# Moving the low parts of the MLP's tiles to VectorE, and reordering loads and roots

### Which function is being tuned?

```python
xn = _layernorm(x)                                   # no affine part
# attention, one head, D = 128
qkv = xn @ Wqkv + bqkv
q, k, v = split(qkv)
attn = softmax(q @ k.T * D**-0.5)
s = (attn @ v) @ Wo + bo
# gated MLP with ternary weights, FF = 1792
gate_w = gate_t * gate_s[:, None]; up_w = up_t * up_s[:, None]; down_w = down_t * down_s[:, None]
hidden = silu(xn @ gate_w.T) * (xn @ up_w.T)
g = silu(hidden @ down_w.T)
return x + s * g
```

### What does the change do?

The low parts of `hidden` are taken by VectorE instead of GpSimd in the batches from the second on: chunk 0's directly behind `gate_chunk(b, 0)`, chunk 1's ahead of the last low part of the probabilities, those of the chunks 2 to 12 behind the gate chunk that follows each, and chunk 13's ahead of `finish_group`. GpSimd keeps them in the first batch. GpSimd issues the weights of chunks 4 and 5 (`load_gate_up(2)`) as soon as `wo` has landed, and each later pair one chunk earlier. SyncE's loads of the third batch's x, and of the residual behind them, wait until the weights of chunks 6 and 7 have landed. The variance and the Newton steps of the second batch's layernorm move from ahead of the first batch's `gate_chunk(0, 4)` to behind `gate_chunk(0, 5)`.

```diff
--- before.py
+++ after.py
@@ -298,6 +298,8 @@
             load_x(1)
             sp.dma_start(bo_row[:], bo.to_broadcast([P, H])).then_inc(rows_loaded, 16)
             sp.dma_start(half_down_s[:], down_s.to_broadcast([P, H])).then_inc(rows_loaded, 16)
+
+            sp.wait_ge(gu_loaded[3], 32)
             load_x(2)
             for b in range(B):
                 load_x_out(b)
@@ -357,13 +359,16 @@
                 pool.dma_start(gate_w[:, :, cols], gate_rows[:, :, cols]).then_inc(first_gate_loaded[c], 16)
                 pool.dma_start(up_w[:, :, cols], up_rows[:, :, cols]).then_inc(first_up_loaded[c], 16)
             load_gate_up(1)
+            pool.wait_ge(wo_loaded, 16)
+            load_gate_up(2)
             for b in range(B):
                 for c in range(FC):
-                    take_hidden_lo(b, c)
+                    if b == 0:
+                        take_hidden_lo(b, c)
                     if b == 0 and c == 3:
                         take_qkv_lo(0, range(0, 2))
-                    if b == 0 and c + 2 < WP:
-                        load_gate_up(c + 2)
+                    if b == 0 and c + 3 < WP:
+                        load_gate_up(c + 3)
                     if b == 0 and c == 6:
                         take_rows_lo(1, range(0, HT))
                     if b == 0 and c == 7:
@@ -772,6 +777,11 @@
                 dve.wait_ge(step, 2)
                 nc.vector.tensor_scalar(scale, inverse, W_SCALE, None, ALU.mult).then_inc(step, 1)
 
+            def take_hidden_lo(b, c):
+                dve.wait_ge(hi_made, b * FC + (c + 1))
+                nc.vector.tensor_tensor(hid_lo[:, c, :], hidden[:, c % 2, :], hid_hi[:, c, :],
+                                        ALU.subtract).then_inc(lo_made, 1)
+
             first_stats(0)
             first_stats(1)
             first_variance(0)
@@ -844,8 +854,6 @@
             take_qkv_hi(0, 0)
             take_qkv_hi(0, 1)
             layernorm_stats(1)
-            layernorm_variance(1)
-            layernorm_newton(1)
             gate_chunk(0, 4)
             dve.wait_ge(norm_step, NORM_STEPS + 2)
             row_maximum(0, 0)
@@ -859,6 +867,8 @@
             invert_sum(0, 0)
             scale_probs(0, 0)
             gate_chunk(0, 5)
+            layernorm_variance(1)
+            layernorm_newton(1)
             take_probs_lo(0, 0)
             invert_sum(0, 1)
             scale_probs(0, 1)
@@ -897,6 +907,7 @@
 
             for b in range(1, B):
                 gate_chunk(b, 0)
+                take_hidden_lo(b, 0)
                 row_maximum(b, 0)
                 negate_maximum(b, 0)
                 row_maximum(b, 1)
@@ -917,9 +928,12 @@
                 invert_sum(b, 3)
                 take_probs_lo(b, 2)
                 scale_probs(b, 3)
+                take_hidden_lo(b, 1)
                 take_probs_lo(b, 3)
                 for c in range(2, FC):
                     gate_chunk(b, c)
+                    if c >= 3:
+                        take_hidden_lo(b, c - 1)
                     if c == 5:
                         split_o(b)
                     if c == 6:
@@ -938,6 +952,7 @@
                             layernorm_newton(b + 2)
                 if b + 2 < B:
                     layernorm_apply(b + 2)
+                take_hidden_lo(b, FC - 1)
                 finish_group(b)
 
         @block.tensor
```

### What did one profiled run look like?

How to read it: one execution, slowest core, us unless ns; L and a number is a source line. 1 busy time by engine, 2 the same in 40 slices (tenths; PEclk the granted TensorE clock), 3 DMA queues, 4 the chain that set the end, 5 groups by cost and what they waited for, 6 DMA issues and landing times.

```text
span 370.5 us, 5457 instructions
## 1 busy us (share of the span) xinstructions
PE 364.1 (98%) x2108; PEld 191.0 (52%) x2108; DVE 216.4 (58%) x455; ACT 138.1 (37%) x241; POOL 121.2 (33%) x115
## 2 busy tenths in 40 slices
PE   8998999999999999999999999999999999999996
PEld 8843464464474444644456444464447444444445
DVE  6678877667566654377657655334256665443336
ACT  2563755324116443333212744333211654334101
POOL 6058449728001235332600234333200123433100
PEclk9999999999999999999999999999999999999999
DMA  8999967920114443000003443000001440000011
GB/s 158 256 301 203 122 100 107 181 27 1 39 67 137 99 99 129 0 3 0 28 30 127 103 100 70 2 1 2 0 30 71 141 97 5 2 0 1 2 57 57
DMA packets 55641, 27.37 MB, mean 74 GB/s; under 512 B 41408, under 2 KB 49600, under 8 KB 55616
## 3 DMA queue, kind: packets, MB, share of 16 engines
q1 hardware_dynamic: 39504, 21.51, 21.7%
q0 software_dynamic: 15680, 5.51, 13.1%
q10 hardware_dynamic: 432, 0.02, 0.1%
HBM read 20.99 MB, written 4.19 MB: 68 GB/s over the span
## 4 chain that ended last, share of the span: by engine, by line
PE 90%; DMA 6%; POOL 1%; ACT 1%; DVE 0%; issue 0%; SPq 0%; DVEq 0%
PE psum L947 54%; PE psum L1092 26%; DMA up_w<-in_up_t 4%; PE psum L964 3%; DMA wqkv_sb<-in_wqkv 2%; PE psum L969 1%; PE psum L1048 1%; PE psum L1047 1%; PE psum L1036 1%; PE psum L1031 1%; PE psum L1030 1%; PE psum L1050 1%; DMA x_both<-in_x 1%; POOL gate_w L357 0%; POOL hid_lo L351 0%; ACT probs L478 0%
## 5 line engine op out<-in xcount | busy, mean ns | idle before, releaser
L351 POOL TENSOR_TENSOR hid_lo<-hidden,hid_hi 128x512 f16<-128x512 f32 x56 | 65.5, 1169 | 206.5 <-ACT hid_hi L460 206.3
L1092 PE MATMUL psum<-down_w,hid_hi 128*128 128x512 f16 (+2 forms) x336 | 88.8, 308 | 0.0
L1092 PE MATMUL psum<-down_w,hid_lo 128*128 128x512 f16 (+2 forms) x336 | 88.4, 308 | 0.0
L947 PE MATMUL psum<-xn_hi,gate_w 128*128 128x512 f16 x216 | 81.9, 379 | 1.7 <-DMA up_w<-in_up_t 1.7
L947 PE MATMUL psum<-xn_lo,gate_w 128*128 128x512 f16 x216 | 81.9, 379 | 0.0
L947 PE MATMUL psum<-xn_lo,up_w 128*128 128x512 f16 x216 | 81.9, 379 | 0.0
L947 PE MATMUL psum<-xn_hi,up_w 128*128 128x512 f16 x216 | 81.9, 379 | 0.0
L460 ACT ACTIVATE hid_hi<-hidden 128x512 f16<-128x512 f32 x56 | 35.2, 628 | 92.0 <-DVE hidden L737 92.0
L731 DVE SCALAR_TENSOR_TENSOR gate_act<-gate_act,psum 128x512 f32<-128x512 f32 x56 | 38.4, 685 | 51.3 <-ACT gate_act L455 51.1
L737 DVE SCALAR_TENSOR_TENSOR hidden<-gate_act,hid_scale,psum 128x512 f32<-128x512 f32 x56 | 41.9, 748 | 10.7 <-PE psum L947 9.5
L455 ACT ACTIVATE gate_act<-psum,tanh_scale 128x512 f32<-128x512 f32 x56 | 38.0, 679 | 24.6 <-PE psum L947 24.6
(11 more groups left out here) (136 smaller groups left out, 404.6 us busy)
## 6 DMA issues: line engine op xcount, KB each, us to landing
x_both<-in_x SPq DMA_DIRECT2D x16, 256.0 KB, 4.2
x_out<-in_x SPq DMA_DIRECT2D x16, 256.0 KB, 4.1
out<-x_out SPq DMA_DIRECT2D x12, 256.0 KB, 2.0
down_w<-in_down_t POOLq DMA_DIRECT2D x4, 448.0 KB, 8.4
gate_w<-in_gate_t POOLq DMA_DIRECT2D x6, 256.0 KB, 6.0
up_w<-in_up_t POOLq DMA_DIRECT2D x6, 256.0 KB, 7.5
wqkv_sb<-in_wqkv SPq DMA_DIRECT2D x2, 384.0 KB, 5.0
out<-x_out SPq DMA_DIRECT2D x4, 128.0 KB, 1.7
```

The lines of the kernel that those rows point to most:

```text
L351: nc.gpsimd.tensor_tensor(hid_lo[:, c, :], hidden[:, c % 2, :], hid_hi[:, c, :], ALU.subtract).then_inc(lo_made, 1)
L947: last = nc.tensor.matmul(out, stationary, moving, start=(n == 0), stop=(n == len(terms) - 1))
L1092: last = nc.tensor.matmul(down_bank(n, lo, hi), half[:, c, bass.ts(t, P)], down_w[:, c, lo:hi], start=(c == 0 and half is hid_hi), stop=(c ...
```

### What were the times without the change?

| | |
|---|---|
| median of 3 runs | 373.12 us (372.99 to 374.02) |
| the profiled execution | 372.34 us |
| its span, first to last instruction | 370.5 us |
| mean granted TensorE clock | 0.999 of full speed |
| PE busy | 364.1 us (98% of the span), 2108 matmuls |
| DVE busy | 216.4 us (58%), 455 instructions |
| ACT busy | 138.1 us (37%), 241 |
| POOL busy | 121.2 us (33%), 115 |
| `hid_lo` on POOL (L351) | 56 of them, 65.5 us, 1169 ns each |

### What did the forecast say?

The prediction took TensorE to bound the kernel, so only its waits move the time: 373.1 - 1.7 (weights' wait ended) + 3.4 (three added waits) = 374.8 us, range 372.4 to 376.3.

### Faster or slower?

Slower: a run takes 1.5% more time than it did.

| | before | changed |
|---|---|---|
| median | 372.99 us (5 runs) | 378.86 us (5 runs, 378.25 to 379.20) |
| ratio | | 1.0152, 95% interval 1.0130 to 1.0174 |
| profiled execution, its span | 372.34 us, 370.5 us | 378.86 us, 376.9 us |
| granted TensorE clock | 0.999 | 1.000 |

The account below looks back on a forecast made before the run.

Parts of the forecast that it names:

- Three waits of 1.12 us, 3.4 us in all: At chunk 4's gate matmuls in three batches, TensorE waits about 1.12 us each for chunk 2's gate product: +3.4 us.
- The first row maximum: On VectorE, batches from the second on: starts near 115.7 us, not 114.26 us, behind chunk 0's low part: 1.45 us later.
- The slack of TensorE behind the gate product: Chunk 2's gate product ends at 126.11 us, TensorE's chunk 4 starts at 126.44 us: 0.33 us of slack.
- The low part of chunk 1 fits into idle time: On VectorE, it fits into an idle 0.84 us before the last low part of the probabilities.
- Taking the whole wait for the weights as a gain, -1.7 us: TensorE's 1.68 us wait at 32.71 us for weights of chunks 4 and 5 ends, all of it gained: -1.7 us.
- Nothing for the roots: The second batch's roots move by a few us where TensorE has over 1 us in hand; nothing counted.

### Why the direction was right and the size wrong

**The main cause.** The change put the low part of chunk 0, with its wait for ScalarE's high part, ahead of the row maxima in VectorE's list. The softmax chain behind it alternates between VectorE and ScalarE, keeps its length of 11.17 us when it starts later, and ends in the gate product of chunk 2, for which TensorE then waits, once in each of the batches two to four. With the same subtraction behind the first low part of the probabilities, all else as changed, the kernel took 374.62 us against 378.86 us (and 377.89 us in a second session); all three waits were gone from the trace, though VectorE did the same 497 instructions. With all low parts back on GpSimd it took 373.72 us, and the changed kernel 377.89 us on the same chip: 4.17 us for VectorE's low parts, of the 4.63 us by which the changed kernel lies above the kernel before (373.26 us there).

**Three waits of 1.12 us, 3.4 us in all: the mechanism held, the size was low.** The first row maximum was forecast 1.45 us later, and came 1.39 us later (2.05 us behind the start of `hidden`, not 0.66). The slack of TensorE behind the gate product was put at 0.33 us, and was 0.17 us: the forecast counted from 110.04 us, which is the modelled end of the matmul ahead (109.82 + 0.22), while the second batch's first matmul started at 109.88 us and chunk 4's at 126.28 us. TensorE in the kernel before:

```profile
109.82 0.22 PE L1092 MATMUL psum<-down_w,hid_lo 128*128 128x128 f16 x1
109.88 0.38 PE L947 MATMUL psum<-xn_hi,gate_w 128*128 128x512 f16 x1
...
126.28 0.38 PE L947 MATMUL psum<-xn_hi,gate_w 128*128 128x512 f16 x1
```

In the changed kernel another 0.06 us lie between the end of the gate product (129.76 us) and its matmul (129.82 us), so each wait is 1.39 - 0.17 + 0.06 = 1.28 us. By the starts of the matmuls, 0.216 us apart, each delayed TensorE just that much, and the stretches that hold one are 1.26 to 1.30 us longer. So the term is 3.8 us. The trace lists 1.11 or 1.12 us of idle time for each, since it leaves out the 0.16 us that the modelled end of the matmul ahead still covers; that this equals the forecast 1.12 us is chance.

**The low part of chunk 1 fits into idle time: right.** It ran from 127.48 us in the gap ahead of the last low part of the probabilities, and the chain from row maximum to gate product kept its 11.17 us.

**Not in the sum: the end of the second batch.** There the low part of chunk 13 stands behind the layernorm of the fourth batch. It took 1.64 us instead of 0.69 us, while GpSimd subtracted beside it, and the down projection waited for it; VectorE, GpSimd and TensorE in the changed kernel:

```profile
178.94 2.75 DVE L682 TENSOR_SCALAR x_both<-x_both,mean_var,rstd 128x512 f32<-128x512 f32 x4
181.61 1.64 DVE L782 TENSOR_TENSOR hid_lo<-hidden,hid_hi 128x512 f16<-128x512 f32 x1
...
180.21 4.05 POOL L337 TENSOR_TENSOR xn_rows_lo<-x_both,xn_rows_hi 128x512 f16<-128x512 f32 x3 [17.59 <-ACT xn_rows_hi L425]
...
182.80 0.38 PE L1107 MATMUL psum<-down_w,hid_lo 128*128 128x512 f16 x1
183.30 0.39 PE L1107 MATMUL psum<-down_w,hid_hi 128*128 128x512 f16 x1
```

The low part was ready at 183.25 us. The stretch lost 0.3 us more than its neighbour (89.87 against 89.59 us), in this trace and in the four others in which VectorE takes this low part; with the low parts back on GpSimd it lost nothing.

**Taking the whole wait for the weights as a gain, -1.7 us, is the step that failed.** The wait for the weights of chunks 4 and 5 did end, and gave 1.85 us. All of it was lost again ahead of the second batch, since other results then came too late for TensorE. Its lead over the kernel before, counted from the start of chunk 2 (us; a minus sign: behind):

| where TensorE starts | loads moved alone | loads and roots moved | changed |
|---|---|---|---|
| chunk 4 | 1.85 | 1.84 | 1.84 |
| the projection of V | 1.75 | 1.18 | 1.17 |
| the probabilities times V | 0.67 | -0.06 | -0.07 |
| the chunk behind the output projection | 0.17 | -0.56 | -0.56 |
| the second batch's projections | -0.35 | -0.55 | -0.88 |
| the second batch | -0.35 | -0.55 | -0.88 |

With the loads moved alone 1.1 us went to a wait for V's low part, 0.5 us to waits for the two parts of the attention output, and 0.5 us to a wait for the transposed x. V's low part was ready 1.64 us ahead of its matmul in the kernel before. VectorE's list up to it starts from the projections of Q and K, ahead of chunk 4, so it does not move up with chunk 4: this alone would have cost 0.2 us of the 1.85. It came another 0.92 us later: two roundings at the head of that list took 2.10 us instead of 1.17 us, beside GpSimd's subtractions. By the medians that kernel took 373.71 us against 373.77 us: no gain, where 1.7 us was booked. In the changed kernel the first batch's term is +0.9 us, where -1.7 us was forecast.

**Nothing for the roots: nearly right.** Adding them to the moved loads made TensorE wait 0.7 us for the last exponential, but shortened its later wait for the transposed x, so that the first batch grew by 0.2 us (92.23 against 92.03 us from chunk 2 to the second batch); putting them back into the changed kernel shortened it by 0.61 us. Loads and roots together cost 0.46 us by the medians, with an interval of the ratio that reaches from 0.9994 to 1.0030, where -1.7 us was forecast.

**The corrected sum.** 3.8 us for the three waits, 0.3 us for the end of the second batch and 0.9 us for the first batch make 5.0 us, which is what both traces of the changed kernel show from the start of chunk 2 on. Measured were 5.9 us in the first session and 377.89 - 373.26 = 4.6 us in the second. The sum leaves out the start, which differs from execution to execution by more than what remains: chunk 2 began at 18.20 us in the one profiled execution of before, at 19.58 and 18.98 us in the two of the changed kernel, and latest, at 20.32 us, in the kernel that had the loads and roots of before. The change takes no part in it as far as the traces go. In the changed kernel's first trace 0.8 us of the later start come from TensorE's first matmuls (see the last section) and 0.6 us from the gate product of chunk 0, behind a ScalarE operation that waited for the transfer of `wqkv_sb` until 17.14 us (15.75 us before). The first transfers that the change moves were issued later than that: at 17.89 us before, at 19.09 us in the changed kernel. How much of the 5.9 us the start made in the medians of five runs is not shown.

### What carries over to other kernels?

Work moved to an idle engine costs by where it stands in that engine's list: ahead of a chain of short steps between two engines it costs its own time and its wait, less the slack behind the chain, once for each pass, while a few steps further down it cost nothing here. Before a wait of the bound engine is booked as a gain, look up for each result that the engine needs next by how much it is ahead of time (V's low part: 1.64 us), whether it moves up too, and what will run beside its makers then. Take what a wait costs, and the slack, from the starts of the matmuls on both sides of it, not from the idle time listed or from the modelled end of a matmul.

### What was unexpected of the hardware?

VectorE's operations slowed down when GpSimd worked beside them: the low part of chunk 13 took 1.64 us beside a run of GpSimd subtractions, and 0.69 us elsewhere; a Newton step on 128 x 4 elements took 1.01 us beside a GpSimd subtraction that began at 44.09 us, and 0.16 us in the other steps. VectorE's timeline of the changed kernel, first batch:

```profile
44.27 1.01 DVE L625 SCALAR_TENSOR_TENSOR rs_u<-rs_t,var_eps 128x4 f32<-128x4 f32 x1
45.71 0.16 DVE L625 SCALAR_TENSOR_TENSOR rs_u<-rs_t,var_eps 128x4 f32<-128x4 f32 x1
```

The Trainium skill, GPSIMD Engine Reference, section Specifications, states that GpSimd shares its SBUF interfaces with VectorE and contends with VectorE instructions that have two SBUF inputs or run in a 2-port mode. Both operations here have two SBUF inputs, so the trace agrees; no run took GpSimd's work away to test it.

The lost time follows one pattern in all eight traces: a VectorE operation that was slowed ended a fixed time behind the GpSimd operation beside which it had begun. The 53 roundings to `qkv_hi` that began beside one ended 0.28 or 0.29 us behind its end and took up to 1.40 us (0.41 to 0.43 us elsewhere), the five low parts of chunk 13 ended 0.55 us behind it, and the Newton steps 0.01 or 0.02 us. The 136 gate products that began beside one, with an operand in PSUM, took 0.67 to 0.69 us, as elsewhere.

The start varies between executions: the 44 matmuls that warm TensorE up took 6.68 us before and 7.61 us in the changed kernel, from the same start. TensorE's timelines, before and changed:

```profile
1.14 6.68 PE L1116 MATMUL psum<-ones 128*128 128x128 f32 x44 [1.14 <-POOL ones L316]
```

```profile
1.14 7.61 PE L1131 MATMUL psum<-ones 128*128 128x128 f32 x44 [1.14 <-POOL ones L318]
```

The second execution of the changed kernel showed 7.37 us, and the kernel with the low parts back on GpSimd 7.91 us. In every trace these matmuls start 0.21 us apart at first and 0.11 us apart later, the lower and the upper of TensorE's two levels (1.2 and 2.4 GHz) by their spacing. What differs is when that changes, with TensorE at work since 1.14 us in all of them: at 4.3 us before, at 6.2 and 5.8 us in the two traces of the changed kernel, and between 4.5 and 6.9 us in the other five.
